# A decoder layer on one core: orders in the attentions, and raw rows into the expert layer's gate

## What was changed

In the self-attentions GpSimd's scale for the first half of the next batch's layer norm goes from step 14 to step 15 of the group, behind the last mask. VectorE divides at step 2 and takes the residual of the inverse at step 3, in place of the other way round. The splitting of the cross-attention's output weights into high and low parts begins at step 14 of its group and not at step 6.

In the expert layer's front, the rows go into the transposes and the gate's product as they were loaded. GpSimd computes -mean x rstd x (sum of the gate's weights) + bias beside it, VectorE multiplies the product by rstd and adds the two. The sums of the gate's weights come from a product with a matrix of ones. ScalarE issues the small stores of the first two pairs of batches between the last exponentials, and those of the other two right after them. The loads of the second bias wait for the first gather.

```diff
-        half = ({(0, 15): 0, (1, 11): 1} if crosses(b + 1) else {(0, 14): 0, (1, 0): 1}).get((g, q))
+        half = ({(0, 15): 0, (1, 11): 1} if crosses(b + 1) else {(0, 15): 0, (1, 0): 1}).get((g, q))
...
-    swaps = [..., (3, FIRST_CROSS + 3, 6)]
+    swaps = [..., (3, FIRST_CROSS + 3, 14)]
...
                 if q == 2 and in_groups(n - 1):
+                    divide(n - 1)
+                if q == 3 and in_groups(n - 1):
                     residual_of_inverse(n - 1)
-                if q == 3 and in_groups(n - 1):
-                    divide(n - 1)
...
# expert layer, SyncE
+            sp.wait_ge(gathered[0], 16 * R)
             for i in range(RING):
                 tile(0, i)
             sp.wait_ge(placed, 4)
             sp.wait_ge(loaded[weight_sem[LENT]], 16)
-            sp.wait_ge(gathered[0], 16 * R)
             load_weights(LENT)
...
# GpSimd, in layernorm(b), and a new function
-                for t in range(NB):
-                    if t not in ON_ACT:
-                        pool.tensor_scalar(gx[b][:, t], gx[b][:, t], rec_tok[:, NB * b + t, 1:2],
-                                           rec_tok[:, NB * b + t, 2:3], ALU.mult, ALU.add).then_inc(g_norm[1], 1)
+            def shift(b):
...
+                pool.tensor_tensor(logits[:, ts], gate_sums.unsqueeze(1).broadcast_to([P, NB, E]),
+                                   rec_tok[:, ts, 2].unsqueeze(2).broadcast_to([P, NB, E]), ALU.mult).then_inc(shifted, 1)
+                pool.wait_ge(shifted, 2 * b + 1)
+                pool.tensor_tensor(logits[:, ts], logits[:, ts], bg_rows.unsqueeze(1).broadcast_to([P, NB, E]),
+                                   ALU.add).then_inc(shifted, 1)
...
# ScalarE
-            def normalize_batch(b):
-                act.wait_ge(g_ln, 4 * (b + 1))
-                for t in ON_ACT:
-                    act.activation(gx[b][:, t], gx[b][:, t], ACT.Identity, scale=rec_tok[:, NB * b + t, 1:2],
-                                   bias=rec_tok[:, NB * b + t, 2:3]).then_inc(g_norm[0], 1)
...
-            for i in range(PAIRS - 1):
-                exponent(i)
+                if b == B - 1:
+                    exponent(0)
+            exponent(1)
             take_gate(B - 1)
+            store_rec(0)
+            exponent(2)
+            store_rec(1)
             exponent(PAIRS - 1)
-            for i in range(2):
+            for i in range(2, PAIRS):
                 store_rec(i)
...
                 act.activation(at_col[:, ts, 0], same_col[:, ts], ACT.Copy, scale=numbers_p).then_inc(col_ready[0], 1)
-            for i in range(2, PAIRS):
-                store_rec(i)
...
# VectorE, in choose(i)
-                    op = dve.tensor_tensor(logits[:, NB * b:NB * (b + 1)],
-                                           logits_back(b).rearrange("p (t c) -> p t c", t=NB)[:, :, 0:E],
-                                           over_tiles(bg_rows, NB), ALU.add)
+                    bs = slice(NB * b, NB * (b + 1))
+                    op = dve.tensor_tensor(cand[:, bs], logits_back(b).rearrange("p (t c) -> p t c", t=NB)[:, :, 0:E],
+                                           over_experts(rec_tok[:, bs, 1]), ALU.mult)
                 step(op)
+                stepped()
+                step(dve.tensor_tensor(logits[:, ts], logits[:, ts], cand[:, ts], ALU.add))
...
+            weigh(0)
             choose(2)
             spread_counts(0)
-            for i in range(PAIRS - 1):
+            for i in range(1, PAIRS - 1):
                 weigh(i)
...
# TensorE
             def turn(b, t):
-                wait_normed(pe, b, t)
+                pe.wait_ge(loaded[b], 16)
...
+                    for k in range(KT):
+                        pe.matmul(sums_bank, ones, wg[:, k, 0:E], start=k == 0, stop=k == KT - 1)
```

More of the change, by code:

```diff
@@ L174, in attention_layers @@
     SWAP_UNIT = {0: ("q", FIRST_CROSS - 1), 1: ("k", FIRST_CROSS - 1), 2: ("v", B - 1, NB - 1), 3: ("wo", B - 1, NB - 1)}
-    swaps = [(1, FIRST_CROSS - 3, 9), (0, FIRST_CROSS - 3, 14), (2, FIRST_CROSS - 2, 6), (3, FIRST_CROSS + 3, 6)]
+    swaps = [(1, FIRST_CROSS - 3, 9), (0, FIRST_CROSS - 3, 14), (2, FIRST_CROSS - 2, 6), (3, FIRST_CROSS + 3, 14)]
     swap_at = {}
@@ L973, in expert_layer @@
         same = take(E)
+        ones = take(P)
+        gate_sums = take(E)
         numbers_i = take(N_NUMBERS, I32)
@@ L1000, in expert_layer @@
         b1_bank = hidden[:, 3, 0:E * KT]
+        sums_bank = hidden[:, 3, 2 * P:2 * P + E]
         def logits_back(b):
@@ L1009, in expert_layer @@
         loaded = sems("loaded", B)
-        g_stats, g_ln, g_norm, g_full = sem("g_stats"), sem("g_ln"), [sem("g_norm_act"), sem("g_norm_pool")], sem("g_full")
+        g_stats, g_ln, g_full = sem("g_stats"), sem("g_ln"), sem("g_full")
+        sums_ready, shifted, carried = sem("sums_ready"), sem("shifted"), sem("carried")
         g_copied, g_gate, lg_copied = sem("g_copied"), sem("g_gate"), sem("lg_copied")
@@ L1026, in expert_layer @@
         out_tokens = x_out.rearrange("b s d -> (b s) d")
-        N_CONST = 16
+        N_CONST = 17
         N_STATS = 2 * NB
-        ON_ACT = (0, 1)
         weight_sem = {e: 2 * (e % NB) + (1 if e < NB else 0) for e in range(E)}
@@ L1034, in wait_weights @@
             eng.wait_ge(loaded[weight_sem[e]], 16 * 3)
[L1036 to L1040, removed]
         @block.sync
@@ L1050, in load_weights @@
                         sp.wait_ge(g_full, NB * (2 * (e - NB) + m + 1))
+                        sp.wait_ge(g_stats, N_STATS * (2 * (e - NB) + m) + NB)
                     sp.dma_start(W_all[m][:, e], (W1, W2)[m][e].rearrange("(k p) d -> p k d", p=P)).then_inc(
@@ L1094, in _ @@
             pool.memset(rec_tok[:, :, 3], 0.0).then_inc(const_step, 1)
-            pool.wait_ge(const_step, 9)
+            pool.memset(ones, 1.0).then_inc(const_step, 1)
+            pool.wait_ge(const_step, 10)
             pool.affine_select(out=ident[:], in_=ident[:], compare_op=ALU.not_equal, fill=1.0, base=0,
@@ L1120, in layernorm @@
                 pool.tensor_tensor(rec_tok[:, ts, 2], rec_tok[:, ts, 2], ln_const[:, 2], ALU.mult).then_inc(g_ln, 1)
+            def shift(b):
+                ts = slice(NB * b, NB * (b + 1))
                 pool.wait_ge(g_ln, 4 * b + 4)
-                for t in range(NB):
-                    if t not in ON_ACT:
-                        pool.tensor_scalar(gx[b][:, t], gx[b][:, t], rec_tok[:, NB * b + t, 1:2],
-                                           rec_tok[:, NB * b + t, 2:3], ALU.mult, ALU.add).then_inc(g_norm[1], 1)
-            layernorm(0)
+                pool.wait_ge(sums_ready, 1)
+                pool.tensor_tensor(logits[:, ts], gate_sums.unsqueeze(1).broadcast_to([P, NB, E]),
[3 more added lines that the diff above has]
+                                   ALU.add).then_inc(shifted, 1)
+            pool.memset(rows[:], 0.0).then_inc(const_step, 1)
             pool.wait_ge(route, 4)
@@ L1130, in _ @@
                 pool.affine_select(out=carry[:, c, 0:NT], in_=carry[:, c, 0:NT], compare_op=ALU.is_ge, fill=0.0,
-                                   base=-1 - P * c, pattern=[[E, NT], [0, E]], channel_multiplier=-1)
-            pool.memset(rows[:], 0.0).then_inc(const_step, 1)
-            for b in range(1, B):
+                                   base=-1 - P * c, pattern=[[E, NT], [0, E]], channel_multiplier=-1).then_inc(carried, 1)
+            for b in range(B):
                 layernorm(b)
+                if b == 2:
+                    pool.wait_ge(const_loaded, 16 * 3)
+                if b >= 2:
+                    shift(b - 2)
+            shift(B - 2)
+            shift(B - 1)
             pool.wait_ge(rec_stored, 16 * PAIRS)
@@ L1206, in store_rec @@
                     act.dma_start(x_in.rearrange("b (t p) d -> p (b t) d", p=P)[:, ts, D:DX], rec_tok[:, ts]).then_inc(rec_stored, 16)
-            normalize_batch(0)
             for b in range(B):
@@ L1211, in _ @@
                 take_turned(b, 1)
-                if b + 1 < B:
-                    normalize_batch(b + 1)
                 if b >= 1:
@@ L1216, in _ @@
                 take_turned(b, 2)
-                if b == 0:
+                if b == 1:
                     act.copy(b1_cols[:].rearrange("p e k -> p (e k)"), b1_bank)
+                    act.copy(gate_sums, sums_bank).then_inc(sums_ready, 1)
                 take_turned(b, 3)
-            for i in range(PAIRS - 1):
-                exponent(i)
+                if b == B - 1:
+                    exponent(0)
+            exponent(1)
             take_gate(B - 1)
+            store_rec(0)
+            exponent(2)
+            store_rec(1)
             exponent(PAIRS - 1)
-            for i in range(2):
+            for i in range(2, PAIRS):
                 store_rec(i)
@@ L1322, in choose @@
                 dve.wait_ge(g_gate, 2 * (2 * i + 1) + 2)
+                dve.wait_ge(shifted, 2 * (2 * i + 2))
                 for b in range(2 * i, 2 * i + 2):
```

(18 more changed lines are left out.)

## What the kernel has to compute

```python
def _layernorm(x, axis=-1, eps=1e-05):
    m = jnp.mean(x, axis=axis, keepdims=True)
    v = jnp.var(x, axis=axis, keepdims=True)
    return (x - m) / jnp.sqrt(v + eps)
...
    logits = x_flat @ Wg + bg                    # x_flat: the layer norm's rows
    probs = jax.nn.softmax(logits, axis=-1)
    assignments = jnp.argmax(probs, axis=-1)
    h = jnp.einsum('nd,edh->neh', x_flat, W1) + b1[None]
    h = jax.nn.gelu(h, approximate=False)
    eo = jnp.einsum('neh,ehd->ned', h, W2) + b2[None]
    selected = ...                               # eo of the assigned expert
    out = (w * selected).reshape(N, T, d)        # w: the assigned expert's probability
```

## The kernel as it stood

| what | value |
|---|---|
| median of 3 runs (lowest to highest) | 2038.52 us (2037.73 to 2043.76) |
| the profiled execution's own time | 2036.4 us |
| span of the profile | 2034.7 us |
| PE busy | 1882.0 us (92%) |
| DVE busy | 1342.8 us (66%) |
| ACT busy | 1140.2 us (56%) |
| POOL busy | 1000.9 us (49%) |
| granted TensorE clock, mean | 0.977 |

### Profiler output for the unedited kernel

One profiled execution on the slowest core, in us unless ns is written; L12 is line 12 of the kernel. 1 busy time (PEld: TensorE's weight loads), 2 busy tenths in 40 slices (PEclk: granted clock), 3 DMA queues, 4 the chain that ended last, 5 costly groups with the idle time before them and its releaser, 6 DMA issues. The chain is left out here.

```text
span 2034.7 us, 34889 instructions
## 1 busy us (share of the span) xinstructions
PE 1882.0 (92%) x10942; PEld 1325.2 (65%) x10942; DVE 1342.8 (66%) x2837; ACT 1140.2 (56%) x2179; POOL 1000.9 (49%) x1147
## 2 busy tenths in 40 slices
PE   2999999999999999999999999999999835999997
PEld 2666666767666766656666666666666324898896
DVE  3666676666667676767575757575765335688886
ACT  3455554555555465655565655565655515787885
POOL 3354555455545555445444545555554434345454
PEclk9999999999999999999999999999999967899999
DMA  6444545545454575445454544535443369322220
GB/s 202 105 101 110 123 103 131 120 107 135 109 132 100 124 182 125 110 113 125 105 125 105 119 111 111 119 87 127 91 103 79 74 201 333 121 78 88 79 86 21
DMA packets 138089, 239.96 MB, mean 118 GB/s; under 512 B 31114, under 2 KB 32434, under 8 KB 137872
## 3 DMA queue, kind: packets, MB, share of 16 engines
q1 hardware_dynamic: 105728, 191.00, 34.7%
q0 software_dynamic: 21968, 46.42, 11.6%
q10 hardware_dynamic: 10240, 0.64, 0.3%
HBM read 115.63 MB, written 50.02 MB: 81 GB/s over the span
## 5 line engine op out<-in xcount | busy, mean ns | idle before, releaser
L535 ACT ACTIVATE attn_probs<-attn_sT 128x512 f32<-128x512 f32 (+3 forms) x1024 | 529.1, 519 | 484.5 <-PE attn_sT L826 480.0
L442 POOL TENSOR_TENSOR attn_probs<-attn_probs 128x512 f32<-128x512 f32 (+2 forms) x384 | 531.1, 1401 | 177.0 <-PE attn_o_ps L841 125.7
L641 DVE TENSOR_REDUCE attn_m_col<-attn_sS 128x1 f32<-128x512 f32 x512 | 342.6, 687 | 193.9 <-PE attn_sS L810 186.1
L826 PE MATMUL attn_sT<-attn_stack 98*128 98x512 f32 (+2 forms) x1024 | 387.6, 390 | 2.8 <-ACT attn_probs L535 2.8
L810 PE MATMUL attn_sS<-attn_stack 97*128 97x512 f32 (+2 forms) x1024 | 369.3, 371 | 14.5 <-DVE attn_m_col L641 6.0
L647 DVE CUSTOM_DVE_ANT_0 attn_sS<-attn_sS,attn_cT_low 128x128 f32<-128x128 f32 x496 | 241.2, 504 | 191.1 <-PE attn_sS L810 187.5
L826 PEld LDWEIGHTS attn_sT<-attn_stack 98*128 98x128 f32 x1024 | 188.0, 189 | 210.1 <-ACT attn_probs L535 115.6
L430 POOL TENSOR_SCALAR_AFFINE_SELECT attn_probs<-attn_probs 128x256 f32<-128x256 f32 x256 | 132.0, 516 | 361.7 <-ACT attn_probs L535 361.6
L841 PE MATMUL attn_o_ps<-attn_probs,attn_V 128*32 128x512 f32 (+3 forms) x2048 | 233.5, 527 | 24.3 <-POOL attn_probs L430 19.6
L810 PEld LDWEIGHTS attn_sS<-attn_stack 97*128 97x128 f32 x1024 | 193.9, 190 | 70.1 <-DVE attn_m_col L641 18.3
L790 PE MATMUL attn_pj<-attn_xT_high,attn_w_high 128*128 128x512 f32 x384 | 153.1, 399 | 3.9 <-DVE attn_w_low L607 3.9
(11 more groups left out here) (190 smaller groups left out, 3765.0 us busy)
## 6 DMA issues: line engine op xcount, KB each, us to landing
attn_stack<-attn_stage SPq DMA_DIRECT2D x672, 128.0 KB, 2.3
attn_rows<-in_x_dram SPq DMA_DIRECT2D x64, 256.0 KB, 4.0
attn_rows<-x_after_self SPq DMA_DIRECT2D x64, 256.0 KB, 4.2
moe_w<-in_L_ffn_W_dram SPq DMA_DIRECT2D x16, 1024.0 KB, 14.9
attn_stack<-attn_stage POOLq DMA_DIRECT2D x96, 128.0 KB, 3.4
x_after_self<-attn_rows SPq DMA_DIRECT2D x32, 256.0 KB, 2.6
x_after_self<-in_L_attn_b_dense_dram POOLq DMA_DIRECT2D x32, 256.0 KB, 5.0
attn_rows<-in_ctx_dram SPq DMA_DIRECT2D x32, 256.0 KB, 3.0
```

Of the source, the lines that this page charges most:

```text
L442: pool.tensor_tensor(total, total, tile_of(n, kb)[:, js, q0:S], ALU.add).then_inc(added, 1)
L535: act.activation(tile_of(n, kb)[:, j, q0:S], sT[:, i % 2, q0:S], ACT.Exp, scale=SCALE).then_inc(exp_done, 1)
L641: dve.tensor_reduce(to, sS[:, k % 2], AX_X, ALU.max).then_inc(s_free, 1)
L826: pe.matmul(sT[:, i % 2, q0:S], stack[0:ROW_MAX + 1, n % 2, 1, j, kb * P:(kb + 1) * P], stack[0:ROW_MAX + 1, n % 2, 0, j, q0:S], start=Tru ...
```

## Forecast, written ahead of the run

The prediction took TensorE as the limit in the self-attentions and a serial chain in the expert layer's front. 2038.5 - 4 (attentions) - 10 (front) = 2024.5 us; it predicted 2025 us, 8 times in 10 between 2016 and 2034.

## Timing with the edit

The edit saved 1.7% of the run time.

The kernel went from 2038.12 us (median of 4 runs, 2035.56 to 2043.76) to 2006.48 us (4 runs, 2002.78 to 2010.81): 31.6 us less, a ratio of 0.9832 with a 95% interval of 0.9802 to 0.9863. The forecast was 2025 us, between 2016 and 2034. The profiled execution of the change took 2010.81 us, the slowest of its four, so that the two profiles differ by 25.7 us of span and not by 31.6; all that follows on where the time went is read from the profiles.

The account below looks back on a forecast made before the run.

Parts of the forecast that it names:

- Exchanging the division with the residual removes nothing: Self-attentions, VectorE: swapping the two operations was to gain nothing, as the refinement waits for both.
- The later splitting is also neutral: Attentions: splitting the output weights later was to change nothing; no gain counted.
- The scale behind the last mask: Self-attentions, seven batches: TensorE's longest mask waits fall to 0.34 us, 6 us in all, 4 us counted.
- The expert layer's front: Expert layer: raw rows start the transposes earlier, the choice and the sort behind it move along; 10 us counted.
- The choice of the experts: Expert layer's front: with raw rows the choice was to end near 1697 us, 10 us earlier.
- the last small stores: Expert layer's front: issued before the sort instead of inside it, so the gather should begin near 1714 us.
- the cost, a microsecond or two: Expert layer's front: a slower gather, sharing queues with the weights' 14 loads, may take back this much.
- The way to a slower time: Expert layer's front: load-fed transposes keep TensorE's clock low, choice ends near 1712, kernel about 2046 us; slower by over 0.3%: 0.07.

## Looking back

### Why the prediction was right on the direction and wrong on the size

Most of the measured gain lies in the attentions: 4 us were forecast there, and the two profiles differ there by 22.6. The main cause is one that the prediction put at nothing. A VectorE operation with two operands in SBUF and a GpSimd operation that ran beside it held each other up, and TensorE waited for one or the other. Exchanging VectorE's division with its residual took 10.4 us from the self-attention when it was done alone, and moving the splitting of the output weights alone took 4.8 us from one group of the cross-attention. GpSimd's scale behind the last mask, the only part that was counted, gave 7.0 us alone.

**"Exchanging the division with the residual removes nothing" failed, and this is the largest error.** The argument was that the refinement, the next step on VectorE, waits for both. That is true, but it looks only at the order of dependence. The division, which multiplies two SBUF tensors, lay beside one of GpSimd's masks in 29 groups of the self-attention, and this mask took 0.81 us in place of 0.41; TensorE waited for it. With the exchange alone 10.4 us went from the self-attention, and the kernel took 2026.81 us against 2037.28. When the division was left in its place but read one operand from PSUM, the mask took 0.41 us and 10.5 us went. The hint stood in the trace of the kernel before: TensorE waited 37 times for a mask, and seven scales explain seven. The prediction took the mean of the other thirty waits, 0.34 us, as a floor that would stay, and did not ask what made them.

**"The later splitting is also neutral" failed as well.** Before, a subtraction of two SBUF tensors met a GpSimd addition of 2.36 us and took 2.51 us in place of 0.68; a maximum behind it came late, TensorE waited 2.30 us, and its granted clock was 0.54 in the 6 us from 886 us on. With the splitting alone moved this group was 4.8 us shorter and the kernel took 2031.66 us against 2035.58. Kernels with the old place differ there by up to 2.8 us among themselves, so the part that the clock adds is not fixed.

**The scale behind the last mask: mechanism right, its size too small.** In seven groups TensorE waited 1.2 us for the last mask, which stood behind a layer norm's scale on GpSimd. These waits were to fall to 0.34 us, 6 us in all, of which 4 were counted, as the next group's masks were to lose some. With this move alone 7.0 us went from the self-attention, and no such loss is to be seen.

The Trainium skill, "SBUF — State Buffer", section "SBUF: two separate sides", says that VectorE and GpSimd share one port pair, and that a VectorE operation with two SBUF inputs and a GpSimd operation that reads SBUF exclude each other for a whole instruction, the first to start holding the pair. The runs agree: 0.81 and 0.41 us for the mask, 2.51 and 0.68 us for the subtraction, and no collision with an operand in PSUM. That the whole instruction blocks holds here to within 0.15 us of its recorded end.

**The expert layer's front: the first half right, the second mis-sized.** The choice of the experts was to end 10 us earlier, as the transposes no longer wait for the layer norm while VectorE's statistics still take 2.8 us a batch; counted from the first load of the rows it ended 10.9 us earlier (38.6 against 49.5 us), and the statistics of the last four batches, some 2.7 us each, stand in the chain between the loads and the choices. Then the last small stores of each token's four numbers were to land about 10 us earlier, since they are issued before the sort. They took 21.13 us in place of 10.99, and counted from the first load the last one landed only 4.9 us earlier (1680.38 + 21.13 - 1639.63 = 61.9 against 1712.90 + 10.99 - 1657.13 = 66.8). The first product of the experts gained 6.2 us where 10 were counted. The prediction said that the queues are shared with the weights, but put the cost, a microsecond or two, on the gather, which took 3.59 us in place of 4.89; it belonged to the stores. With 8 MB of the weights held back the first product came 10.0 us earlier still. That the stores land late because of the weights beside them is therefore shown; that holding weights back pays is not, as only some 2 us reached the end.

The Trainium skill, "DMA: Bandwidth & Descriptors", section "Queues, rings and completion order", says that each DMA engine goes round between the queues it has work for, a packet at a time. The stores' median times to land, 16.0 us with the weights beside them and 6.9 us with 8 MB of the weights held back, go with that; the order of single packets was not read.

**The way to a slower time did not come.** TensorE was to stay at its lower clock for lack of work while it waits for loads, and the kernel was to take 2046 us. In the kernel after, the granted clock was 0.50 at 1645 to 1650 us, 0.90 in the next 5 us and 1.00 from 1655 on, with TensorE busy 5.00 of 5 us from 1650 to 1670: raw rows gave it work without a gap.

The parts alone measured 10.5 (division), 11.0 (scale), 4.3 (front) and 3.9 us (splitting) by their medians, together 29.6, with 95% intervals of 4 to 5 us to either side of each; the whole measured 31.6. So the parts account for the whole within the noise, but the single medians are too coarse to be held against the 10.4, 7.0 and 4.8 us read inside the profiles.

### What to carry to other kernels

When VectorE and GpSimd work side by side, look for operations of one shape with two durations in the timeline: here the longer one was waiting inside its own busy time, and no row of waits named the engine that held it up. Put VectorE operations with two SBUF operands into GpSimd's gaps, or give them an operand in PSUM, where TensorE waits for the result; 21 masks stayed long beside another such operation in the kernel after, and TensorE hardly waited for them. When small transfers are moved earlier, ask which stream of large ones they now run beside; their landing may not move with their issue.

### What the runs showed of the hardware

The last group of the attentions, with the same work in all kernels, took 16.5 us in five profiles, those of the kernels before and after among them, and 23.1 us in three others (division, scale and front alone). In those three the granted clock was 0.50 from 1610 to 1620 us or from 1620 to 1630, in that group; in the kernel before it was 1.00 there, and TensorE was busy 7.4 of 10 us from 1610 to 1620. What decides it was not found. It can hide a gain of the size of one part, so the parts were read from the stretch of groups 2 to 29, not from the ends of the profiles. The times of single executions show the clock too. Of ten executions with the scale alone, the three with a mean granted clock of 0.971 or 0.972 took 2036.9 to 2038.3 us, the other seven, at 0.977 to 0.980, 2024.6 to 2027.9 us. Of ten with the front alone, the five at 0.970 to 0.974 took 2036.4 to 2042.8 us, the five at 0.978 to 0.981 took 2023.4 to 2029.6 us. The kernel before, measured beside them, took 2040.9 to 2045.8 us in the seven executions at 0.971 or 0.972, and 2032.5 to 2038.8 us in the thirteen at 0.976 to 0.979. Held against these by the clock, the medians put the front at some 7 us in either group (2044.4 - 2037.1 and 2035.9 - 2028.3), as its profile does, and not at 4.3.
